# Linear attention with one denominator per head, its reciprocals spread through a table in DRAM

## What was changed

Denominators and numerators are computed apart. GpSimd builds `kden`, a block-diagonal form of the key sums (128 rows by 32 columns per batch and group), so that 16 matmuls accumulate the denominators of four batches in one bank, one row per head. VectorE adds epsilon and takes the reciprocal of 128x112, once per half. SyncE writes that to a table in DRAM and reads it back with each head's row broadcast over its 32 partitions. ScalarE copies the unscaled numerators out of PSUM, and VectorE multiplies them by the table in eight pieces of 128x448. The projections of queries and gates use three PSUM banks instead of four, and the order of the queues changes. GpSimd's product with the gate waits per piece.

```diff
+        z_dram = nc.dram_tensor("z_rows", (2, H, 4 * S), F32, kind="Internal").ap()
...
             sp.dma_start(wo1[2], wo1_in).then_inc(wo1_ld, 16)
+            for n in range(2):
+                sp.wait_ge(z_step, 2 * n + 2)
+                for j in range(4):
+                    sp.dma_start(z_dram[n, :, j * S:(j + 1) * S], zc[j * HD:j * HD + H, n, :]).then_inc(z_moved, 16)
+                sp.wait_ge(z_moved, 128 * n + 64)
+                for h in range(HG):
+                    sp.dma_start(zrec[h * HD:(h + 1) * HD, :, n * HALF:(n + 1) * HALF],
+                                 z_dram[n].rearrange("(g h) w -> h g w", h=HG)[h].partition_broadcast(HD)
+                                 ).then_inc(z_moved, 16)
             for m, size in enumerate(SH_CHUNKS):
...
 # TensorE
-                if i >= 4:
-                    pe.wait_ge(q1_relu, i - 3)
-                product(ps[:, 4 + i % 4, 0:HALF], [(piece(wq1, k, m * P, P), piece(hT, k, n * HALF, HALF))
+                if i >= 3:
+                    pe.wait_ge(q1_relu, i - 2)
+                product(ps[:, 5 + i % 3, 0:HALF], [(piece(wq1, k, m * P, P), piece(hT, k, n * HALF, HALF))
...
+            def denominators(n):
+
+                pe.wait_ge(q1_sv, 4 * n + 4)
+                if n == 1:
+                    pe.wait_ge(z_step, 1)
+                for g in range(G):
+                    for j in range(4):
+                        b = 4 * n + j
+                        last = mm(ps[j * HD:(j + 1) * HD, 4, 0:S], kden[:, b, g, :], qT[:, g, b * S:(b + 1) * S],
+                                  start=g == 0, stop=g == G - 1)
                 last.then_inc(at_mm, 1)
+            def numerators(b):
+
+                if b >= 4:
+                    pe.wait_ge(at_ev, b - 3)
+                for g in range(G):
+                    for h in range(HG):
+                        r = slice(h * HD, (h + 1) * HD)
+                        last = mm(ps[r, b % 4, g * S:(g + 1) * S], kvc[r, b * G + g, :],
+                                  qT[r, g, b * S:(b + 1) * S], start=True, stop=True)
+                last.then_inc(at_mm, 1)
...
-            pe.wait_ge(ksr_set, 1)
+            pe.wait_ge(kden_set, 2)
             pe.wait_ge(y_sv, 2 * NT)
-            for b in range(2):
-                attend(b)
-                query(6 + b)
+            denominators(0)
+            for b in range(4):
+                numerators(b)
+            query(6)
+            query(7)
             pe.wait_ge(w_low, nth("wg1b"))
-            for b in range(2, B):
-                attend(b)
-                gate(b - 2)
-            for i in range(B - 2, 8):
+            gate(0)
+            denominators(1)
+            for b in range(4, B):
+                numerators(b)
+            for i in range(1, 8):
                 gate(i)
...
 # ScalarE
+            def numerators_save(b):
+                act.wait_ge(at_mm, b + b // 4 + 2)
+                fn(qT[:, :, b * S:(b + 1) * S], ps[:, b % 4, 0:G * S].rearrange("p (g t) -> p g t", g=G), ACT.Copy
+                   ).then_inc(at_ev, 1)
...
 # VectorE
+            def denominators(n):
+                dve.wait_ge(at_mm, 5 * n + 1)
+                v.tensor_scalar(zc[:, n, :], ps[:, 4, 0:S], Z_EPS, None, ALU.add).then_inc(z_step, 1)
+                dve.wait_ge(z_step, 2 * n + 1)
+                v.reciprocal(zc[:, n, :], zc[:, n, :]).then_inc(z_step, 1)
+
+            def attended(i):
+                n, m = i // 4, i % 4
+                half = slice(n * HALF, (n + 1) * HALF)
+                dve.wait_ge(at_ev, 4 * n + 4)
+                dve.wait_ge(z_moved, 128 * n + 128)
+                v.tensor_tensor(qT[:, m, half], qT[:, m, half], zrec[:, m, half], ALU.mult).then_inc(at_sv, 1)
...
-            for b in range(2):
-                attend(b)
-                query(6 + b)
-            for b in range(2, B):
-                attend(b)
-                for j in ((), (), (), (0,), (1, 2), ())[b - 2]:
-                    gated_low(j)
+            denominators(0)
+            query(6)
+            query(7)
             low("wo1", wo1)
-            for i in range(3, 8):
+            for i in range(4):
+                attended(i)
+            denominators(1)
+            for i in range(4, 8):
+                attended(i)
+            for i in range(8):
                 gated_low(i)
...
 # GpSimd
+            nc.gpsimd.affine_select(out=kden, in_=ks[:].unsqueeze(3).broadcast_to([P, B, G, HD]),
+                                    compare_op=ALU.is_ge, fill=0.0, base=0,
+                                    pattern=[[0, B], [P, G], [-HD, HD]], channel_multiplier=1).then_inc(kden_set, 1)
+            pool.wait_ge(kden_set, 1)
+            nc.gpsimd.affine_select(out=kden, in_=kden, compare_op=ALU.is_ge, fill=0.0, base=HD - 1,
+                                    pattern=[[0, B], [-P, G], [HD, HD]], channel_multiplier=-1).then_inc(kden_set, 1)
...
-                pool.wait_ge(at_sv, 4 * n + 4)
+                pool.wait_ge(at_sv, i + 1)
```

## The program it belongs to

```python
q = query @ Wq.T                              # 896 x 512
gate = sigmoid(query @ Wg.T + bg)
k, v = split(kv @ Wkv.T)
q = feature_map(q); k = feature_map(k)        # x+1 if x > 0, else exp(x)
kv_summary = einsum('bhsd,bhse->bhde', k, v)  # 32 x 32 per batch and head
k_sum = k.sum(axis=-2)                        # 32 per batch and head
z = 1 / (einsum('bhld,bhd->bhl', q, k_sum) + 1e-6)
attn = einsum('bhld,bhde->bhle', q, kv_summary) * z
out = attn * gate @ Wo.T
```

## The kernel as it stood

| | before |
|---|---|
| timed runs, median of 3 (lowest to highest) | 909.89 us (908.16 to 911.04) |
| profiled execution, span | 907.0 us |
| PE busy | 885.2 us (98%) |
| DVE busy | 506.5 us (56%) |
| ACT busy | 349.2 us (39%) |
| POOL busy | 153.2 us (17%) |
| granted TensorE clock, mean | 0.997 |

### Its profile

How to read it: one execution, slowest core, us unless ns; L and a number is a source line. 1 busy time by engine, 2 the same in 40 slices (tenths; PEclk the granted TensorE clock), 3 DMA queues, 4 the chain that set the end, 5 groups by cost and what they waited for, 6 DMA issues and landing times.

```text
span 907.0 us, 16248 instructions
## 1 busy us (share of the span) xinstructions
PE 885.2 (98%) x6896; PEld 726.0 (80%) x6896; DVE 506.5 (56%) x787; ACT 349.2 (39%) x510; POOL 153.2 (17%) x146
## 2 busy tenths in 40 slices
PE   5999999999999999999999999999999999999997
PEld 5968787878787878788999888887788888877656
DVE  5554454453545455785344344699657387776225
ACT  4633424334333333665253311344652454444110
POOL 0022223132223131210000000014003312222110
PEclk9999999999999999999999999999999999999999
DMA  9011010101020103049900100700221599999837
GB/s 342 20 36 36 1 35 1 35 1 36 1 83 1 36 1 116 1 95 275 303 14 1 44 4 0 285 1 2 109 84 67 206 348 362 358 359 313 294 138 267
DMA packets 30760, 106.87 MB, mean 118 GB/s; under 512 B 3522, under 2 KB 4546, under 8 KB 26978
## 3 DMA queue, kind: packets, MB, share of 16 engines
q1 hardware_dynamic: 25154, 87.46, 27.9%
q0 software_dynamic: 4672, 16.82, 5.8%
q10 hardware_dynamic: 864, 1.57, 0.5%
HBM read 87.18 MB, written 18.66 MB: 117 GB/s over the span
## 4 chain that ended last, share of the span: by engine, by line
PE 87%; DVE 7%; ACT 3%; issue 1%; POOL 0%; DMA 0%; DVEq 0%; ACTq 0%; POOLq 0%
PE ps L645 21%; PE ps L646 19%; PE ps L647 19%; PE ps L1116 6%; PE ps L707 3%; PE ps L1102 3%; PE ps L722 2%; PE ps L923 2%; PE ps L921 2%; PE ps L922 2%; PE ps L755 1%; PE ps L1064 1%; PE ps L1065 1%; PE ps L1066 1%; DVE arena L1828 1%
## 5 line engine op out<-in xcount | busy, mean ns | idle before, releaser
L645 PE MATMUL ps<-arena_r 128*125 128x512 f32 (+2 forms) x544 | 206.8, 380 | 2.9 <-DVE arena_r L1533 2.9
L646 PE MATMUL ps<-arena_r 128*125 128x512 f32 (+2 forms) x544 | 198.9, 366 | 0.0
L647 PE MATMUL ps<-arena_r 128*125 128x512 f32 (+2 forms) x544 | 198.8, 366 | 0.0
L645 PE MATMUL ps<-hT,arena_r 128*128 128x448 f32 (+1 forms) x368 | 136.5, 371 | 0.5 <-DVE hT L1563 0.3
L647 PE MATMUL ps<-hT,arena_r 128*128 128x448 f32 (+1 forms) x368 | 134.5, 366 | 0.0
L646 PE MATMUL ps<-hT,arena_r 128*128 128x448 f32 (+1 forms) x368 | 134.5, 365 | 0.0
L645 PEld LDWEIGHTS ps<-arena_r 128*125 128x125 f32 (+1 forms) x544 | 102.7, 189 | 21.9 <-issue 4.0
L647 PEld LDWEIGHTS ps<-arena_r 128*125 128x125 f32 (+1 forms) x544 | 102.3, 188 | 13.9
L646 PEld LDWEIGHTS ps<-arena_r 128*125 128x125 f32 (+1 forms) x544 | 102.6, 189 | 10.9
L1190 ACT ACTIVATE arena<-arena,mbias,mscale 125x448 f32<-125x448 f32 x96 | 66.1, 752 | 99.5 <-DVE arena L1640 99.5
L2093 POOL TENSOR_TENSOR arena<-arena 125x448 f32<-125x448 f32 x28 | 32.3, 1154 | 259.0 <-ACT arena L1190 259.0
(11 more groups left out here) (252 smaller groups left out, 1328.5 us busy)
## 6 DMA issues: line engine op xcount, KB each, us to landing
land_e<-in_e SPq DMA_DIRECT2D x16, 1408.0 KB, 7.9
arena<-in_e SPq DMA_DIRECT2D x21, 512.0 KB, 7.6
sorted_rows<-arena POOLq DMA_DIRECT2D x1, 7453.0 KB, 60.6
arena<-in_e SPq DMA_DIRECT2D x5, 1408.0 KB, 6.4
land_c<-in_ctx SPq DMA_DIRECT2D x8, 752.0 KB, 4.4
arena<-sorted_rows SPq DMA_DIRECT2D x21, 257.0 KB, 10.1
land_w<-in_gu SPq DMA_DIRECT2D x8, 512.0 KB, 17.9
arena<-in_e SPq DMA_DIRECT2D x21, 192.0 KB, 9.8
```

Source lines behind the costliest of these rows:

```text
L645: mm(into, a[0], w[0], start=begins and i == 0, stop=False)
L646: mm(into, a[0], w[1], start=False, stop=False)
L647: last = mm(into, a[1], w[0], start=False, stop=ends and i == len(operands) - 1)
```

## Expected

TensorE was taken as only just the bound: 4.7 us of matmuls plus 2.6 of waits minus 1.0 for fewer PSUM banks gave 6.3 us, perhaps 0.5 more from smaller output-stage gaps; forecast 903.2 us, range 900 to 907.5.

## Measured

New time over old: 0.9968, so close to no change.

The changed kernel takes 906.42 us (median of 13 runs, 903.75 to 911.45) against 910.19 us for the kernel before in the same sessions (13 runs). The ratio is 0.9968 with a 95% interval of 0.9953 to 0.9984: by it the kernel is 2.9 us faster, between 1.5 and 4.3 us, where 6.7 us were forecast (the two medians lie 3.8 us apart). The profiled execution took 906.42 us, its span is 904.6 us; that of the kernel before was 907.0 us.

The account below looks back on a forecast made before the run.

Parts of the forecast that it names:

- Small matmuls halved: In TensorE's attention stretch, numerators fall from 13.6 to 6.8 us and denominators add 2.1 us, saving 4.7 us.
- VectorE's reciprocals mostly off the path: VectorE's eight reciprocals, 23.6 us, mostly don't bound the stretch; TensorE's waits, about 2.6 us together, should go.
- Three PSUM banks for the projections: At the query projections, the fourth query waits for the first relu, costing TensorE about 1.0 us.
- The round trip hidden: Before the output projection, the second table starts near 605 us, returns near 614, and should just be hidden by the gates.

Follow-up runs that it names:

- run 2: Not a run label: the words belong to "can run 2% slower at full clock", said of the same matmuls; no run has this name.

## Looking back

### Why the prediction was right in its direction and wrong in its size

The main cause of the small gain: the change does save TensorE 6.7 us up to the last gate, but the second half's reciprocals come back from DRAM too late, and VectorE's products and splits behind them run into GpSimd's products; TensorE stands idle for 3.66 us, and its clock then falls to half, which costs 1.5 us more. Setting the second table out about 4 us earlier, by one change of place in VectorE's order (the weights queued behind the table move forward with it), took the kernel from 908.55 us before to 900.37 us (ratio 0.9884, 0.9821 to 0.9948) and the stage from the third query's first matmul to the seventh token tile's update, which takes 74.57 us in the kernel before and 71.00 us in the changed one, to 66.27 us; with the second trip left out, and the first half's reciprocals used in its place, it took 65.81 us. The change as made measured 0.9968 (0.9953 to 0.9984), 2.9 us.

- **Small matmuls halved: right.** Forecast was 4.7 us of TensorE time (0.85 us for each batch's numerators, 1.04 us for each of the two denominator groups). Measured in the chain: eight batches at 0.80 us (128 records in 3.20 us) and two groups at 0.90 us, 8.2 us in place of 13.3 (eight groups of 1.67 us, each to the start of the next projection), so 5.1 us.
- **VectorE's reciprocals mostly off the path: right.** The kernel before, with its eight reciprocals taken out (23.6 us of VectorE time), started the output projection 49.53 us behind the third query instead of 51.70. These 2.2 us are the waits behind VectorE; 2.6 us were forecast.
- **Three PSUM banks for the projections: right.** The fourth query waited 0.83 us for VectorE's first relu; 1.0 us was forecast.
- **The round trip hidden: wrong, and this is the step that failed.** The prediction had the second table back near 614 us, its products done near 617 and the first three output tiles' inputs ready near 620 us, "when the gates end too". Moved back by the 1.88 us by which this stretch began later in the changed kernel's trace, the gates did end at 619.8 us, but the inputs were ready at 623.5 us. The reciprocal started at 605.1 us, as forecast (605), and the table was back at 615.2, 1.2 us late. The larger part came behind it: four products took 4.15 us instead of 3, and four splits 4.04 us instead of 3, because two of each began beside a GpSimd gate product and took 1.55 to 1.58 us where the others took 0.62. There was no slack to put either part in. A forecast with the trip ending exactly when it is needed should have carried the wait as its likely case. The first three output tiles need the first half alone, whose gate products had ended by 613.96 us of the changed kernel's own trace, 11 us before its output started; their splits wait because VectorE's order has the second half's products ahead of them. What another order of these two would give was not tested.
- **The clock after a wait: missed.** Nothing in the sum stood for it. At a granted clock of 0.50 the first nine output matmuls took 3.67 us; with TensorE kept busy through the wait by matmuls whose results are not used, the clock stayed at 1.00 and they took 2.16 us.
- **The build of the block-diagonal sums on GpSimd: missed.** It runs between the first attention and the FFN, when VectorE is on the path. A VectorE instruction beside it took 1.64 us instead of 0.75, and TensorE waited 1.57 us for the layer norm instead of 0.37. From VectorE's copy of the last key sums to the end of that wait 5.2 us pass in the kernel before and 6.1 us in the changed one; with the build moved into the FFN the instruction took 0.75 us again and the stretch 5.2 us. So 0.9 us of the added 1.2 us is the collision; the other 0.3 us arise ahead of it, and their cause stays open.

The last gate ended 6.74 us sooner than before, and at the seventh token tile 3.57 us of that are left; less the 0.9 us that the build costs near 408 us, that is 2.7 us, near the measured 2.9 us and inside its interval.

The transfers of the trip, of the kernel after (KB each, median us from issue to landing):

```profile
arena<-z_rows SPq DMA_DIRECT2D x8, 224.0 KB, 4.4
...
z_rows<-arena SPq DMA_DIRECT2D x8, 7.0 KB, 1.4
```

The write is cheap (1.4 us); a read that spreads one quarter of the table over 32 partitions takes 4.4 us. The nearest row before the change, a plain store of 256 KB at 2.8 us, was too low for the reads and too high for the writes. The two misses nearly cancel: 5.8 us for the pair against the 6 us that were forecast, though the last read, for which VectorE waits, took 5.0 us. From the first write's issue to the first product the second trip took 9.2 us in the changed kernel and 9.3 to 10.5 us in the three variants of it that kept the trip.

### What to carry to other kernels

A detour through DRAM is priced from the instruction that produces the data to the last engine that must touch it before the waiting engine can go on, not from issue to landing, and with what runs beside that engine; if that sum ends where the cover ends, expect a wait and move its start forward. Here one line's place in VectorE's order was worth 4.7 us of the stage. A TensorE wait like this one of 3.66 us is charged with the half clock behind it as well (1.5 us here), and work put on an idle GpSimd is charged to VectorE's instructions with two operands in SBUF that run beside it.

### What the runs showed of the hardware that was not expected

**VectorE waits for GpSimd's instruction to end.** VectorE's products and splits with two operands in SBUF (summary lines of the kernel after: duration in ns, minimum, median, maximum) take about 0.62 us alone and up to 1.58 us where a GpSimd product runs beside them, itself up to 1.54 us instead of 1.14. In the kernel after, five of the sixteen began while a GpSimd product ran, and each ended 0.48 to 0.49 us behind the end of that product:

```profile
L1856 DVE TENSOR_TENSOR arena<-arena x8: 614/626/1581, 603.6 to 619.6; 128x448 f32<-128x448 f32 x8
...
L1861 DVE TENSOR_TENSOR hT<-arena,hT x8: 609/611/1559, 621.1 to 626.8; 128x448 fp32r<-128x448 f32 x8
...
L2152 POOL TENSOR_TENSOR arena<-arena x8: 1140/1309/1537, 604.3 to 622.5; 128x448 f32<-128x448 f32 x8
```

The Trainium skill says in SBUF — State Buffer (Terms) that the two engines lock a shared port pair for the full instruction and the loser blocks; these numbers, and the 1.64 us beside the build of the sums, agree.

**The same matmuls can run 2% slower at full clock.** In the FFN, code that the change does not touch, TensorE was fully busy in both traces at a granted clock of 1.00, yet it finished fewer matmuls in the same 20 us (the windows of the kernel before, then after):

```profile
480.00:500.00 20.00, 20.00 (x101) 18.53 (x100) 8.74 (x10) 5.49 (x6) 0.00 (x0) 1.00 0.00 1
```

```profile
480.00:500.00 20.00, 20.00 (x98) 18.16 (x97) 9.23 (x11) 5.98 (x7) 0.00 (x0) 1.00 0.00 1
```

From start to start it is 202.7 ns before and 206.7 ns after, some 1.9 us over the FFN (an estimate: 4 ns for each of some 480 matmuls). It is not the change: of its four variants, whose FFN matmuls are the same, three ran at 202.7 ns and one at 206.7 ns. What sets it these runs don't tell, but single profiles of this kernel differ by that much, and the stage had to be measured from its own start.
